# A two-layer spectral convolution on eight cores: the first pass's constants in one transfer, and the last waits in the order of the stores

## The diff under test

The table in memory now begins with the packed matrices, followed by `row_dft` and `col_dft`, and the three transfers of the first pass's constants (`row_dft`; the packed bytes, into `spec`; `col_dft`) become one, from the table's first 960 words of each partition to `const[:, 1088:2048]`. It is issued behind x's first channel, no longer ahead of it. GpSimd copies the packed words from `const` to `spec` before it unpacks them, since they land where unpacked matrices go. TensorE waits once for the whole table. `lin_t` moves to the columns of `row_dft`. The last waits of ScalarE, for the stores' semaphores, were over slots 0 to 24 and are now over the last 25 stores in their order, the last store's last.

```diff
--- before.py
+++ after.py
@@ -29,27 +29,26 @@
 NEG_IM, RE, IM, HIGH = range(4)
 
 WIDTHS = {
-    "row_dft": NJ * 2 * K0,
-    "col_dft": NW * 2 * K0,
-    "take_c0": P, "take_c1": P, "take_s0": P, "take_s1": P, "ident": P, "center": P,
-    "block": 4, "first_half": 1, "not_first": 1, "swap": C,
-    "pick": 2 * K0, "own1": P, "add1": P, "add1_first": P, "add1_swap": P, "pair_sum": P,
-    "mean": 1, "share": 1, "pick_dc": 1, "row_inv": 2 * H,
+    "take_c0": P, "take_c1": P, "take_s0": P, "take_s1": P, "center": P, "own1": P, "pick": 2 * K0, "swap": C,
+    "ident": P, "add1": P, "add1_first": P, "add1_swap": P, "block": 4, "first_half": 1, "not_first": 1,
+    "pair_sum": P,
+    "mean": 1, "share": 1, "pick_dc": 1, "unused": 23, "row_dft": NJ * 2 * K0, "col_dft": NW * 2 * K0,
+    "row_inv": 2 * H,
 }
 AT, NTABLE = {}, 0
 for _name, _width in WIDTHS.items():
     AT[_name] = NTABLE
     NTABLE += _width
-SOON = AT["col_dft"]
-WHOLE = AT["take_c0"]
+DFT = AT["row_dft"]
 NCONST = AT["row_inv"]
-NBYTES = AT["mean"] - WHOLE
+NBYTES = AT["mean"]
 BYTES = 3 * P
 PACKED = BYTES + 64
+LANDED = DFT - PACKED
 PAIR_SUM = 2 / (GROUP * H * W)
 
 
-assert NBYTES <= 4 * BYTES
+assert NBYTES <= 4 * BYTES and NCONST == 2048
 
 
 def freq(q, b):
@@ -162,11 +161,10 @@
         ci[64 * rep:64 * rep + 32] = 2 / (H * W) * np.cos(a)
         ci[64 * rep + 32:64 * rep + 64] = -2 / (H * W) * np.sin(a)
     halves = np.zeros((P, 4 * BYTES), np.uint8)
-    halves[:, 0:NBYTES] = 2 * t[:, WHOLE:WHOLE + NBYTES] + 2
+    halves[:, 0:NBYTES] = 2 * t[:, 0:NBYTES] + 2
     three = np.zeros((P, PACKED - BYTES))
-    three[:, 0:3] = t[:, WHOLE + NBYTES:NCONST]
-    t = np.concatenate([t[:, 0:WHOLE].astype(np.float32), halves.view(np.float32), three.astype(np.float32),
-                        t[:, NCONST:].astype(np.float32)], 1)
+    three[:, 0:3] = t[:, NBYTES:NBYTES + 3]
+    t = np.concatenate([halves.view(np.float32), three.astype(np.float32), t[:, DFT:].astype(np.float32)], 1)
     return t, ci.astype(np.float32)
 
 
@@ -233,8 +231,8 @@
         xres = sb("xres", W1_AT + W1_WIDTH)
 
         const = sb("const", W_WIDTH)
-        prod, lin_t = const[:, 0:4 * K1 * K1], const[:, 4 * K1 * K1:4 * K1 * K1 + K1 * 32]
-        LIN = 4 * K1 * K1
+        LIN = DFT
+        prod, lin_t = const[:, 0:4 * K1 * K1], const[:, LIN:LIN + K1 * 32]
 
 
         zall = sb("zall", 2 * NP * K0)
@@ -325,8 +323,7 @@
 
             return view(mrs, 0, [[0, 4], [0, 8], [1, 4]])
 
-        s_soon = sem("s_soon")
-        s_const = sem("s_const")
+        s_table = sem("s_table")
         s_packed = sem("s_packed")
         s_unpacked = sem("s_unpacked")
         s_proj = sem("s_proj")
@@ -469,11 +466,9 @@
                     sp.wait_ge(s_o1t, 3)
                 sp.dma_start(xbuf(slot), xv[ORDER[q]]).then_inc(s_x[slot], 16)
 
-            sp.dma_start(const[:, 0:SOON], table[:, 0:SOON]).then_inc(s_soon, 16)
             load_x(0)
+            sp.dma_start(const[:, LANDED:NCONST], table[:, 0:NCONST - LANDED]).then_inc(s_table, 16)
             load_x(1)
-            sp.dma_start(spec[:, 0:PACKED], table[:, WHOLE:WHOLE + PACKED]).then_inc(s_packed, 16)
-            sp.dma_start(const[:, SOON:WHOLE], table[:, SOON:WHOLE]).then_inc(s_const, 16)
             sp.dma_start(proj_in[0:C, :], proj).then_inc(s_proj, 16)
             for c in range(2, C):
                 load_x(c)
@@ -492,7 +487,7 @@
             sp.dma_start(junk_d[:, :], col_inv).then_inc(s_ci, 16)
             sp.wait_ge(s_lx, 1)
             sp.wait_ge(s_xt, 1)
-            at = WHOLE + PACKED
+            at = NCONST - LANDED
             sp.dma_start(row_inv[0:INV_K, :], table[0:INV_K, at:at + 2 * H]).then_inc(s_inv, 16)
             for q in range(NKEPT, C):
                 load_again(q)
@@ -533,7 +528,6 @@
                 if s:
                     pe.wait_ge(s_cols, s)
                 else:
-                    pe.wait_ge(s_const, 16)
                     pe.wait_ge(s_unpacked, 4)
                 for w in range(NW):
                     if last_pair and w == 2:
@@ -728,7 +721,7 @@
                     nc.tensor.matmul(yb[u % NY], lhs, ci_hi[:, :], start=True, stop=False)
                     nc.tensor.matmul(yb[u % NY], lhs, ci_lo[:, :], start=False, stop=True).then_inc(s_y, 1)
 
-            pe.wait_ge(s_soon, 16)
+            pe.wait_ge(s_table, 16)
             for s in range(NP - 1):
                 row_transform(s, 0)
                 if s:
@@ -935,8 +928,8 @@
                 store(q)
                 if q + 2 < C:
                     upper_bits(q + 2)
-            for slot in range(NSLOT):
-                act.wait_ge(s_out[slot], 16 * sum(stores(q) for q in range(C) if SLOT[q] == slot))
+            for q in range(C - NSLOT, C):
+                act.wait_ge(s_out[SLOT[q]], 16 * sum(stores(n) for n in range(C) if SLOT[n] == SLOT[q]))
 
         @block.vector
         def _(dve):
@@ -1095,11 +1088,13 @@
 
             def unpack(name, width, scale):
                 at = AT[name]
-                packed = spec[:, 0:PACKED].bitcast(U8)[:, at - WHOLE:at - WHOLE + width]
+                packed = spec[:, 0:PACKED].bitcast(U8)[:, at:at + width]
                 nc.gpsimd.tensor_scalar(const[:, at:at + width], packed, scale / 2, -scale, ALU.mult, ALU.add)\
                     .then_inc(s_unpacked, 1)
 
-            pool.wait_ge(s_packed, 16)
+            pool.wait_ge(s_table, 16)
+            nc.gpsimd.tensor_copy(spec[:, 0:PACKED], const[:, LANDED:DFT]).then_inc(s_packed, 1)
+            pool.wait_ge(s_packed, 1)
             unpack("ident", AT["pair_sum"] - AT["ident"], 1.0)
             unpack("take_c0", AT["ident"] - AT["take_c0"], 1.0)
             unpack("pair_sum", P, PAIR_SUM)
```

## The computation

```python
def l0(x, coeff_real, coeff_imag, proj):        # 32 x 32 low modes
    Wc = einsum('or,rijc->oijc', proj, coeff_real) + 1j * einsum('or,rijc->oijc', proj, coeff_imag)
    x_ft = rfftn(x, axes=(-2, -1))
    out_ft = zeros(...)
    out_ft[:, :, :32, :32] = einsum('bcij,oijc->boij', x_ft[:, :, :32, :32], Wc)
    return irfftn(out_ft, s=(512, 512), axes=(-2, -1))

def l1(x, w1, w2):                              # complex weights, 12 x 12 modes, low and high rows
    x_ft = rfft2(x)
    out_ft = zeros(...)
    out_ft[:, :, :12, :12] = einsum('bixy,ioxy->boxy', x_ft[:, :, :12, :12], w1)
    out_ft[:, :, -12:, :12] = einsum('bixy,ioxy->boxy', x_ft[:, :, -12:, :12], w2)
    return irfft2(out_ft, s=(512, 512))

x = x + l0(_gn(x), ...)
x = x + l1(_gn(x), ...)
```

## Baseline

| what | us |
|---|---|
| time, median of 3 runs | 295.69 (295.09 to 296.88) |
| time of the profiled execution | 297.99 |
| span of the slowest core in it | 295.6 |
| spans of the other cores | 290.2 to 295.3 |
| PE busy | 230.4 (78%) |
| DVE busy | 173.4 (59%) |
| ACT busy | 87.7 (30%) |
| POOL busy | 16.0 (5%) |
| transfers | 92.94 MB, mean 314 GB/s over the span |

### Profiler output for the unedited kernel

The page is one execution under the profiler, slowest core; times in us unless marked ns, Lnnn a source line. Parts: engine busy times, 40 slices in busy tenths (PEclk is TensorE's granted clock), DMA queues, the critical chain, the costliest instruction groups (busy, mean ns, idle before and its releaser), DMA issues.

```text
span 295.6 us, 3819 instructions; the slowest of 8 cores (290.2 to 295.6 us)
## 1 busy us (share of the span) xinstructions
PE 230.4 (78%) x1394; PEld 121.0 (41%) x1394; DVE 173.4 (59%) x273; ACT 87.7 (30%) x181; POOL 16.0 (5%) x45
## 2 busy tenths in 40 slices
PE   0249988787999989797797999999995999982000
PEld 0114434343544545564463545554553445541000
DVE  0214433343433385977624999999995899995000
ACT  1333765556375552012323121121111111120000
POOL 0020000000000000655000000000000000000000
PEclk9997999999999999799959999999998899998555
DMA  6999999999999999999999999999899999999993
GB/s 145 300 320 348 328 339 343 335 337 349 330 335 326 328 263 296 296 261 266 246 278 329 335 351 222 343 341 316 300 340 402 346 350 346 345 349 347 350 363 132
DMA packets 14113, 92.94 MB, mean 314 GB/s; under 512 B 2336, under 2 KB 2720, under 8 KB 3216
## 3 DMA queue, kind: packets, MB, share of 16 engines
q1 hardware_dynamic: 9488, 59.16, 64.6%
q10 hardware_dynamic: 4608, 33.56, 32.6%
HBM read 59.15 MB, written 33.55 MB: 314 GB/s over the span
## 4 chain that ended last, share of the span: by engine, by line
DMA 27%; DVE 18%; issue 16%; PE 16%; SPq 11%; ACT 2%; ACTq 1%; DVEq 0%
DMA xres<-in_x_dram 23%; DVE xres L1081 15%; SPq L454 9%; PE pa L504 4%; DMA xres<-n_L_conv_coeff_real_dram 4%; DVE gs L1073 2%; PE pa L571 1%; PE pb L555 1%; PE pb L636 1%; PE pb L714 1%; ACTq L880 1%; PE pb L675 1%; PE m L728 1%; PE t L728 1%; PE pb L544 1%
## 5 line engine op out<-in xcount | busy, mean ns | idle before, releaser
L949 DVE SCALAR_TENSOR_TENSOR junk_d<-xres 128x1024 bf16<-128x1024 f32 x34 | 41.7, 1225 | 71.5 <-DMA xres<-in_x_dram 70.7
L504 PE MATMUL pa<-xres,const 128*64 128x512 f32 x256 | 64.1, 624 | 24.0 <-DMA xres<-in_x_dram 24.0
L799 ACT ACTIVATE gs<-pb 128x512 fp32r<-128x512 f32 x32 | 19.4, 606 | 87.4 <-PE m L729 30.8
L504 PEld LDWEIGHTS pa<-xres,const 128*64 128x64 f32 x256 | 17.3, 140 | 48.5 <-issue 48.1
L714 PE MATMUL pb<-spec,zall 112*32 112x512 f32 x256 | 36.2, 639 | 0.7 <-issue 0.7
L808 ACT ACTIVATE junk_a<-xres 128x1024 bf16<-128x1024 f32 x30 | 31.7, 1055 | 7.6 <-DMA xres<-in_x_dram 7.2
L1081 DVE TENSOR_TENSOR xres<-t,xres 128x512 f32<-128x512 f32 x42 | 26.9, 682 | 1.2 <-PE t L729 0.9
L1081 DVE TENSOR_TENSOR xres<-m,xres 128x512 f32<-128x512 f32 x42 | 26.9, 682 | 0.3
L1081 DVE TENSOR_TENSOR xres<-pa,xres 128x512 f32<-128x512 f32 x40 | 25.7, 683 | 1.3 <-PE pa L729 0.9
L1073 DVE TENSOR_TENSOR gs<-pb,gs 64x512 fp32r<-64x512 f32 x32 | 22.2, 695 | 5.5 <-ACT gs L799 4.5
L1010 DVE STREAM_TRANSPOSE xres<-xres 128x1024 f32<-128x1024 f32 x16 | 18.8, 1218 | 6.1 <-DMA xres<-n_L_conv_coeff_real_dram 3.9
(11 more groups left out here) (130 smaller groups left out, 195.4 us busy)
## 6 DMA issues: line engine op xcount, KB each, us to landing
xres<-in_x_dram SPq DMA_DIRECT2D x43, 1024.0 KB, 31.2
out_dram<-xres ACTq DMA_DIRECT2D x31, 1024.0 KB, 27.0
xres<-n_L_conv_coeff_real_dram SPq DMA_DIRECT2D x24, 128.0 KB, 15.7
xres<-n_L_conv_coeff_imag_dram SPq DMA_DIRECT2D x16, 128.0 KB, 16.2
xres<-n_L_conv_coeff_imag_dram SPq DMA_DIRECT2D x8, 256.0 KB, 7.4
xres<-in_L_conv_w_real_dram SPq DMA_DIRECT2D x4, 288.0 KB, 8.6
xres<-in_L_conv_w_imag_dram SPq DMA_DIRECT2D x4, 288.0 KB, 9.6
xres<-in_x_dram SPq DMA_DIRECT2D x2, 512.0 KB, 34.1
```

The costliest lines, as they stand in the source:

```text
L504: return nc.tensor.matmul(fa[s % 2][64 * i:64 * i + 64, :], con("row_dft", 64 * j, 64), xres[:, at:at + W], start=(j == 0), stop=(j == NJ ...
L799: return nc.scalar.activation(dst, src, ACT.Copy, scale=scale)
L949: nc.vector.scalar_tensor_tensor(junk_d[:, :].bitcast(BF16), xs, 1.0, xs, ALU.mult, ALU.mult, accum_out=sq[:, col:col + 1]).then_inc(s_sqd, 1)
```

## Timing with the edit

The edit hardly moved the run time (-0.42%).

Over 20 runs the changed kernel takes 293.94 us (median; 292.75 to 296.17), the kernel before 295.16 us over 20 runs (293.37 to 296.88). The ratio is 0.9958, 95% interval 0.9941 to 0.9975: 1.2 us less, between 0.7 and 1.7 us. Half a per cent is less than the spread of the single runs, so no pair of traces shows it; the profiled execution of before took 297.99 us, more than any of its 20 timed runs, and the one of after 293.56 us. The spans, 295.6 and 291.4 us, are therefore not to be subtracted. What can be compared is the part of a trace where the eight cores agree.

What follows compares the result with a forecast made beforehand. The prediction took the kernel to be bound by its transfers where the change acts. Savings of 0.5 (rows), 0.2 (queue) and 0.4 us (last waits) summed to 1.1 us less, giving 294.6 us, between 293.4 and 296.2.

Steps and rivals of the forecast that it cites:

- 0.4 us on them: End of kernel: ScalarE steps through waits of ten slots behind the last store's slot, estimated 0.04 us each; 0.4 us saved.
- 4.8 us of tail: End of kernel: engines busy for 0.84 us after 290 us, span ending at 295.6, read as 4.8 us of tail.
- 0.5 us for longer rows: First pass, 5 to 15 us: of about 1.4 us below full rate, some 0.5 us put down to the constants' shorter rows.
- 0.2 us for a queue that starts with x and has two issues fewer: Head of the queue: x is the first transfer and two issues go; 0.2 us taken, the queue being well ahead by then.
- the long issue of 1.21 us: Head of the queue: one of the two issues said to go, of 1.21 us, within the 0.2 us term.
- The strongest way to the other side: First pass: long rows delay x's second channel, TensorE frees slots late, refills slip; 297.0 us; slower by over 1%: 0.06.
- the 1 us that was forecast: First pass: TensorE starts its first pair behind x's second channel, 352 KB later, about 1 us, far ahead of next need.

## Looking back

### Why the prediction came out as it did

The main cause of the measured 1.2 us is a sum of two savings of nearly the same size at the two ends of a kernel that is bound by transfers in between: the end of the program follows the last packet of a store by 0.93 us and no longer by 1.72 us, and x's channels come some 0.8 us earlier at the head. A third, of 0.3 us, lies outside of the cores' spans. The first is shown, the second has an open cause, and so has the third; neither the new waits nor the new head made a difference clear of noise when timed alone.

**The tail.** ScalarE waited for the stores by slot, and waits on stores long landed stood behind the wait for the last one. The prediction put 0.4 us on them, ten waits at 0.04 us each, with the pause between two instructions of SyncE's queue as the price. It was a step that was mis-sized, by the number of waits and not by their price: an instruction of ScalarE holds two of them, the ten instructions behind the last store's wait hold 20, and they start 0.077 us apart, 0.038 us for a wait. The time from the last store packet to the end fell from 1.72 to 0.93 us, 0.79 us on the mean and nearly alike on every core. With 50 more waits added to the kernel before, in 25 instructions, this time grew by 2.20 us and the mean of the cores' spans by 2.20 us (standard error 0.25), so waits behind the last store are paid in full. The prediction also read 4.8 us of tail from the busy share after 290 us; the last store packet of that core ends at 293.8 us of 295.6, so the tail was 1.7 us. No term of its sum used the 4.8 us. The half microsecond that stays between the last packet and the first released wait was not in question; the Trainium skill ("DMA: Bandwidth & Descriptors", section "Anatomy of one DMA — SWDGE (gpsimd) path") puts most of a transfer's fixed cost, about 2 us, into the confirmation that its last byte has landed. The stretch that this case's traces show for it, 0.49 us, is shorter, and lies on another path than the one that the page's section is about.

**The head.** The prediction gave 0.5 us for longer rows and 0.2 us for a queue that starts with x and has two issues fewer, 0.7 us together. The size held and the reason fell. The head is the order of the first loads: the old one has 128 KB of constants ahead of x and the rest behind x's second channel, the new one has all 480 KB behind x's first channel. Behind the constants and four channels both have moved the same bytes. In three profiles with the old head VectorE starts on the fourth channel at 21.44, 20.83 and 20.67 us, in three with the new one at 20.12, 20.39 and 20.11 us: 0.77 us earlier on the mean. But with the constants again in three transfers of short rows, behind x's first channel, it started at 19.86 us, and with the one transfer ahead of x at 19.46 us. Both with the old last waits, these two took 0.8 us (0.1 to 1.4) and 1.2 us (0.6 to 1.9) less than the kernel before. So the 0.5 us for the rows' length is the step that failed, and x's going first is not the cause either. Nor did the long issue of 1.21 us go: it stands at the next transfer, with 1.27 us, though the queue comes to x's third channel 1.03 us earlier. The Trainium skill ("Perfetto Trace Analysis", section "DMA Optimizations") says that small transfers, under 2 KB, carry an overhead of their own and that batching them can pay much. This case's rows hardly bear that out: rows of 1,024 and 1,792 bytes behind x cost the engines 2.63 us, the same bytes in rows of 3,840 bytes 2.56 us. What the three ways of loading that gain have in common is that no transfer of 128 KB stands alone at the head of the queue: from 2 to 5 us the kernel before moves 165 GB/s on the mean of its eight cores, and they move 262 to 290. Engines without work are only a part of that, busy for 0.78 of the stretch against 0.87 to 0.91; the packets of 8 KB of x that start there take 731 ns on the mean in the kernel before and 385 ns in the changed one. Why they are slow behind the small transfer is open: no run took it away alone, or gave it long rows, so that it is the cause is argued and not shown.

**What lies outside of the span.** The prediction had no term for it. The time is 2.39 us longer than the slowest core's span in the 35 runs of the kernel before, 2.12 us longer in the 20 of the changed kernel, 0.27 us less, and 2.08 to 2.13 us in every other kernel with the new table. It is not the number of semaphores (2.11 us with one more), and it does not come from the new last waits (2.43 us with them alone). It also moved, to 1.91 us, when 50 waits were added behind the stores; the cause is open.

**What reaches the end.** The prediction took the savings at the head as full ones. For a delay that is so: with 2 MB more to read behind x's second channel, VectorE started on the fourth channel 6.08 us later, and the mean span grew by 7.0 us (standard error 0.5). For a saving below 1 us no run shows it. The strongest way to the other side, a later second channel that makes the refills slip to 297.0 us, did not happen. The second channel did come later by more than the 1 us that was forecast, at 13.96 us instead of 12.11 us on the mean of the cores, and TensorE started with it; but the wait for the next pair was shorter, and the fourth channel was there earlier.

**The sum.** 0.79 + 0.77 + 0.27 = 1.83 us by the traces' landmarks and the time outside of the span. The change was measured at 1.2 us (0.7 to 1.7), and a build that differs by one unused semaphore at 1.8 us (0.9 to 2.7). That the forecast of 294.6 us, from a sum of 1.1 us, came so near to the 293.94 us is in part luck: a tail that was priced at half and 0.27 us that were not seen are offset by what the 1.83 us exceed the measurement by. Where those 0.6 us are stays open. The landmarks are uncertain (the mean start on the fourth channel differs by up to 0.8 us between kernels with the same head), and the mean spans say less than they do. With the new waits alone the mean span fell by 0.30 us (standard error 0.24) where the tail fell by 0.75 us, and with the new head alone by 0.10 us (0.27). With both it is 289.20 us, 1.1 to 1.4 us under the kernel before, in runs on other occasions. The times of the new waits alone (0.8 us less to 0.9 us more) and of the new head alone (1.2 us less to 0.35 us more) decide nothing.

### What to carry to other kernels

Put the wait that is released last at the end of the last engine's list: each instruction with two satisfied waits behind it cost this kernel 0.077 us, and nothing hides it. Price constants at the head of a bound queue by where they stand before their rows' length: behind x's first channel, cutting them again into three transfers cost nothing, and one transfer ahead of x did better in the mean span by 1.15 us (standard error 0.35) than the same transfer behind x. That order was not timed together with the new last waits; it is the next thing to try. When an effect is below half a per cent, look for a landmark on which all cores agree, enlarge the cost until it shows, and do not take the landmark's saving for the time's before the two have been compared.

### What was not expected of the hardware

The same 480 KB cost the transfer engines 1.86 us ahead of x and 2.56 us behind x's first channel, in packets of the same 3,840 bytes that took 232 and 320 ns; with the constants behind x, a core moves 184 GB/s from 6 to 7 us and 205 from 7 to 8 us on the mean of the eight, with the engines 0.99 busy, while x alone moves 320 to 350. Why these packets are slow there is open. And the time outside of the slowest core's span fell by 0.27 us with the new table and by 0.49 us with 50 more waits, which nothing in the source explains.
